# Joining partial-sum units, moving query projections out of the prologue, and re-spreading side work of an attention kernel

## The edit

- Two R2 units of 512 columns (2 heads x 256) become one of 1024: rows 4n+1 and 4(7-n)+1 share a score bank and an exponential. There were 8 per pair over seven pairs, and are 4.
- The prologue computes pair 0's queries for groups 0 and 7 only; the other six become fill groups of pair 0. Values and router of the last group come behind the scores of step 0. The load of the query weights of pair 1 waits for the last of the six.
- The E groups lie 4, 4, 4, 4 over pairs 0 to 3 (they lay 3, 4, 5, 4).
- In a step in which a value block begins, the step's fill stands just ahead of that block (except where the block is the step's first and a group starts); before, fill was first only where a group ended.

```diff
-        if m2 == m:
-            c1.append(unit("R2", p, m, n=n))
+        if m2 == m and n < 4:
+            c1.append(unit("R2", p, m, n=n, k=7 - n))
...
     if p == 0:
-        ffn = [Group("E", 0, b) for b in range(3)]
-        return (nx[:6] + [Group("T", 0, 0)] + nx[6:8] + nx[10:12] + ffn[:1] + nx[8:10] + nx[12:14] + ffn[1:2]
-                + nx[14:20] + ffn[2:] + nx[20:])
+        q0 = [Group("Q", 0, n) for n in (1, 6, 2, 5, 3, 4)]
+        ffn = [Group("E", 0, b) for b in range(4)]
+        return (q0[:2] + nx[:6] + [Group("T", 0, 0)] + nx[6:8] + q0[2:] + nx[10:12] + ffn[:1] + nx[8:10] + nx[12:14] + ffn[1:2]
+                + nx[14:18] + ffn[2:3] + nx[18:20] + ffn[3:] + nx[20:])
     if p in (1, 2, 3):
-        b0 = (3, 7, 12, 16)
+        b0 = (4, 8, 12, 16)
         ffn = [Group("E", 0, b) for b in range(b0[p - 1], b0[p])]
         return merge_even(q4 + nx, ffn)
...
+
+        self.fill_pos = {}
+        for b in range(0, self.NS, 2):
+            here = self.fill[b]
+            starts = any(x == 0 for g, x in here)
+            ends = any(x + 1 == QUANTA[g.kind] for g, x in here)
+            pv = self.pvs.get(b, [])
+            new = [y for y, (u, key, first, end) in enumerate(pv) if first]
+            if new and (new[0] > 0 or not starts):
+                self.fill_pos[b] = new[0]
+            elif ends and not starts:
+                self.fill_pos[b] = 0
+            else:
+                self.fill_pos[b] = len(pv)
...
         for g in self.groups:
-            dve.append((self.g_end[g] + (1.3 if self.g_end[g] in self.fill_first else 1.9), "evac", g))
-            if g.kind == "Q":
+            b = self.g_end[g]
+            at, n_pv = self.fill_pos[b], len(self.pvs.get(b, []))
+            dve.append((b + (1.9 if at == n_pv else 1.6 if at else 1.3), "evac", g))
+            if g.kind == "Q" and g.p > 0:
...
+        act.append((2.5, "v0", 7))
...
-                kq = kk = kv = 2.0
+                kq = self.g_end[Group("Q", 0, 4)]
+                kk = kv = 2.0
...
@@ -757,29 +773,38 @@
                 e.wait_ge(sem["a_ex"], b - 1)
             for u in here:
                 self.tensor_scores(e, u).then_inc(sem["p_qk"], 1)
-            if b in PLAN.fill_first:
-                for g, x in PLAN.fill.get(b, ()):
-                    self.tensor_fill(e, g, x)
-            for u, key, first, end in PLAN.pvs.get(b, ()):
-                if first and PLAN.block_no[key] >= 1:
-                    e.wait_ge(sem["v_pve"], PLAN.block_no[key])
-                elif first:
-                    e.wait_ge(sem["v_lg"], 1)
-                e.wait_ge(sem["a_ex"], u + 1)
-                if first and key == (5, 4, "F", 15):
-                    e.wait_ge(sem["g_y"], 32)
-                if u in PLAN.mask_no:
-                    e.wait_ge(sem["v_mk"], PLAN.mask_no[u] + 1)
-                self.tensor_pv(e, u, first, end).then_inc(sem["p_pv"], 1)
-            if b not in PLAN.fill_first:
-                for g, x in PLAN.fill.get(b, ()):
-                    self.tensor_fill(e, g, x)
+            if b == 0:
+                self.tensor_v0(e, 7)
+                self.tensor_router(e, range(28, 32))
+            pv = PLAN.pvs.get(b, [])
+            for y in range(len(pv) + 1):
+                if y == PLAN.fill_pos[b]:
+                    for g, x in PLAN.fill[b]:
+                        self.tensor_fill(e, g, x)
+                if y < len(pv):
+                    self.tensor_values(e, *pv[y])
+
+    def tensor_values(self, e, u, key, first, end):
+        sem = self.sem
+        if first and PLAN.block_no[key] >= 1:
+            e.wait_ge(sem["v_pve"], PLAN.block_no[key])
+        elif first:
+            e.wait_ge(sem["v_lg"], 1)
+            e.wait_ge(sem["a_v0"], 8)
+        e.wait_ge(sem["a_ex"], u + 1)
+        if first and key == (5, 4, "F", 15):
+            e.wait_ge(sem["g_y"], 32)
+        if u in PLAN.mask_no:
+            e.wait_ge(sem["v_mk"], PLAN.mask_no[u] + 1)
+        self.tensor_pv(e, u, first, end).then_inc(sem["p_pv"], 1)
 
     def tensor_need(self, e, p, m):
 
         sem = self.sem
         need = []
-        if p > 0:
+        if p == 0:
+            need += [Group("Q", 0, t // 4) for t in super_tiles(m) if Group("Q", 0, t // 4) in PLAN.g_no]
+        else:
             if m == 0:
                 need += [Group("K", p, n) for n in range(8)] + [Group("V", p, n) for n in range(8)]
...
@@ -788,8 +813,9 @@
             e.wait_ge(sem["v_fe"], max(PLAN.g_no[g] for g in need) + 1)
             s0 = PLAN.first_of[(p, m)]
             assert all(PLAN.g_end[g] < s0 for g in need)
-        elif m == 0:
-            e.wait_ge(sem["a_q0"], 24)
...
+            e.wait_ge(sem["a_z0"], 2)
             e.wait_ge(sem["v_ev"], 32)
             e.wait_ge(sem["v_n2"], 1)
 
...
@@ -817,29 +843,41 @@
                     e.wait_ge(sem["dWk"], 16)
                     e.wait_ge(sem["dWq"], 16)
                     e.wait_ge(sem["dWv"], 16)
-                for x, (col, bank) in enumerate(((1, s.RG[2][:, 0:512]), (0, s.RG[2][:, 512:1024]))):
-                    if n >= 1:
-                        e.wait_ge(sem["a_q0"], 3 * n - 2 + x)
+                if n >= 1:
+                    e.wait_ge(sem["a_k0"], n)
+                for ct in range(8):
+                    mm = e.matmul(s.RG[2][:, 0:512], s.WS[:, 1024 + ct * 128:1024 + ct * 128 + 128],
+                                  s.xnT[:, ct * 4096 + n * 512:ct * 4096 + n * 512 + 512],
+                                  start=(ct == 0), stop=(ct == 7), skip_group_check=True)
+                mm.then_inc(sem["p_k0"], 1)
+                if n in (0, 7):
+                    if n == 7:
+                        e.wait_ge(sem["a_z0"], 1)
                     for ct in range(8):
-                        mm = e.matmul(bank, s.WS[:, col * 1024 + ct * 128:col * 1024 + ct * 128 + 128],
+                        mm = e.matmul(s.RG[2][:, 512:1024], s.WS[:, ct * 128:ct * 128 + 128],
                                       s.xnT[:, ct * 4096 + n * 512:ct * 4096 + n * 512 + 512],
                                       start=(ct == 0), stop=(ct == 7), skip_group_check=True)
-                    mm.then_inc(sem["p_q0"], 1)
-                if n >= 1:
-                    e.wait_ge(sem["a_q0"], 3 * n)
-                for t in range(4):
-                    for ct in range(8):
-                        mm = e.matmul(s.FB[:, t * 128:t * 128 + 128],
-                                      s.xnT[:, ct * 4096 + (4 * n + t) * 128:ct * 4096 + (4 * n + t) * 128 + 128],
-                                      s.WS[:, 2048 + ct * 128:2048 + ct * 128 + 128],
-                                      start=(t == 0 and ct == 0), stop=(t == 3 and ct == 7),
-                                      skip_group_check=True)
-                mm.then_inc(sem["p_q0"], 1)
+                    mm.then_inc(sem["p_z0"], 1)
+                if n < 7:
+                    self.tensor_v0(e, n)
                 if n == 3:
                     e.wait_ge(sem["v_snn"], 1)
                     self.tensor_router(e, range(16))
-                elif n > 3:
+                elif 3 < n < 7:
                     self.tensor_router(e, range(4 * n, 4 * n + 4))
+
+    def tensor_v0(self, e, n):
+
+        s, sem = self, self.sem
+        if n >= 1:
+            e.wait_ge(sem["a_v0"], n)
+        for t in range(4):
+            for ct in range(8):
+                c0 = ct * 4096 + (4 * n + t) * 128
+                mm = e.matmul(s.FB[:, t * 128:t * 128 + 128], s.xnT[:, c0:c0 + 128],
+                              s.WS[:, 2048 + ct * 128:2048 + ct * 128 + 128],
+                              start=(t == 0 and ct == 0), stop=(t == 3 and ct == 7), skip_group_check=True)
+        mm.then_inc(sem["p_v0"], 1)
 
     def tensor_router(self, e, tiles):
         s, sem = self, self.sem
@@ -881,6 +919,7 @@
             parts.append((384, 128, s.QT, (4 * x.n + 2) * 128, KT, (4 * x.n + 3) * 128))
         else:
             parts.append((0, 256, s.QT, (4 * x.n + 1) * 128, KT, (4 * x.n + 2) * 128))
+            parts.append((256, 256, s.QT, (4 * x.k + 1) * 128, KT, (4 * x.k + 2) * 128))
         for c0, w, sta, s0, mov, m0 in parts:
             for h in range(2):
                 mm = e.matmul(bank[:, h * 512 + c0:h * 512 + c0 + w],
@@ -1147,16 +1188,16 @@
         e.wait_ge(sem["a_ex"], u + 1)
         eb = s.eb(u)
         if x.kind == "C":
-            cells = [(0, 512, x.i)]
+            cells = [(0, 512, x.i, x.n)]
         elif x.kind == "R1":
-            cells = [(0, 384, 4 * x.n), (384, 128, 4 * x.n + 2)]
+            cells = [(0, 384, 4 * x.n, x.n), (384, 128, 4 * x.n + 2, x.n)]
         else:
-            cells = [(0, 256, 4 * x.n + 1)]
-        for c0, w, i in cells:
+            cells = [(0, 256, 4 * x.n + 1, x.n), (256, 256, 4 * x.k + 1, x.k)]
+        for c0, w, i, n in cells:
             for h in range(2):
                 a = eb[:, h * 512 + c0:h * 512 + c0 + w // 2]
```

(39 more changed lines are left out.)

## The program it belongs to

```python
xn = layernorm(x)                          # x: 8 x 4096 x 1024, no affine part
# branch s: 16 heads of 64; softmax over ALL keys, the causal mask is applied after it
Q, K, V = xn @ Wq, xn @ Wk, xn @ Wv
alpha = softmax(Q @ K.T / sqrt(64))
s = where(causal, alpha, 0) @ V
# branch g: router over 8 experts, one causal head of 128
logits = normed(xn) @ normed(sim) - sigmoid(gates)
m = (logits > 0), with the top 2 where none is;  rw = softmax of the kept logits
q, k, v = sum_e m[t,e] * (xn @ proj_e)     # for q_proj, k_proj, v_proj
attn = causal_softmax(q @ k.T / sqrt(128)) @ v
g = silu(sum_e (m * rw)[t,e] * (attn @ o_proj_e))
out = x + s * g
```

## Where the time went without the edit

| what | value |
|---|---|
| median of 3 runs (lowest, highest) | 2202.3 us (2198.2, 2207.84) |
| profiled execution, its own time | 2195.53 us |
| its span on the slowest core | 2193.8 us |
| ScalarE busy / TensorE busy / VectorE busy | 2054.5 / 1921.3 / 1447.2 us |
| exponentials, 2176 of them: busy, idle before | 1972.9 us, 90.2 us (64.0 of it ended by score matmuls) |
| chain that ended last, by engine | TensorE 58%, ScalarE 20%, issue 14%, VectorE 5% |
| 20 to 60 us: VectorE busy | 8.2 of 10, then 4.6 to 4.9 of each 5 us |
| 60 to 80 us: TensorE busy | 5.00, 4.95, 5.00, 4.95 of each 5 us |
| first score matmul, first exponential | 96.9 us, 97.4 us |
| 95 to 110 us: ScalarE busy | 3.33, 2.45, 3.57 of each 5 us |
| value matmuls waiting for VectorE to empty their bank (to RAW, AO), 1200 to 2195 us | 5.5, 8.5 us |

### Its profile

One profiled execution on the slowest core, in us unless ns is written; L12 is line 12 of the kernel. 1 busy time (PEld: TensorE's weight loads), 2 busy tenths in 40 slices (PEclk: granted clock), 3 DMA queues, 4 the chain that ended last, 5 costly groups with the idle time before them and its releaser, 6 DMA issues.

```text
span 2193.8 us, 67747 instructions; the slowest of 8 cores (2182.7 to 2193.8 us)
## 1 busy us (share of the span) xinstructions
PE 1921.3 (88%) x24014; PEld 1157.4 (53%) x24214; DVE 1447.2 (66%) x5198; ACT 2054.5 (94%) x2288; POOL 130.3 (6%) x162
## 2 busy tenths in 40 slices
PE   5889888999899998999899999997778778898886
PEld 3645554566566664566445554455544444455454
DVE  7567776677676776777677776774444557766563
ACT  4699999999999999999999999998999999999898
POOL 0200000000000000000112222120000000000000
PEclk9999999999999999999999999999999999999997
DMA  8670010001110010101500000012000012179885
GB/s 244 117 77 16 16 21 11 19 16 21 21 21 14 16 31 12 19 17 21 50 12 4 7 12 11 4 16 37 12 9 4 26 37 78 62 230 278 235 269 179
DMA packets 131238, 126.23 MB, mean 58 GB/s; under 512 B 90720, under 2 KB 107360, under 8 KB 130912
## 3 DMA queue, kind: packets, MB, share of 16 engines
q1 hardware_dynamic: 79840, 107.21, 16.3%
q0 software_dynamic: 51072, 14.68, 6.9%
HBM read 103.85 MB, written 32.70 MB: 62 GB/s over the span
## 4 chain that ended last, share of the span: by engine, by line
PE 58%; ACT 20%; issue 14%; DVE 5%; DMA 1%; DVEq 1%; ACTq 0%; POOLq 0%; SPq 0%; POOL 0%
PE RG L886 20%; ACT EB L1365 19%; PE PVB L937 11%; PE FB L967 6%; PE FB L997 5%; PE FB L1007 4%; PE FB L974 3%; PE FB L991 3%; PE FB L993 3%; DVE EB L1160 2%; PE RG L865 1%; DMA EW<-x 1%; PE RG L824 1%; DVE XM L1045 1%; DMA MB<-mT 0%
## 5 line engine op out<-in xcount | busy, mean ns | idle before, releaser
L1365 ACT ACTIVATE EB<-RG 128x1024 bf16<-128x1024 f32 (+2 forms) x2176 | 1972.9, 1042 | 90.2 <-PE RG L886 64.0
L1160 DVE SCALAR_TENSOR_TENSOR EB<-EB 128x256 bf16<-128x256 bf16 (+3 forms) x1904 | 703.6, 418 | 165.1 <-ACT EB L1365 162.9
L886 PE MATMUL RG<-QT,KTb 64*128 64x256 bf16 (+1 forms) x2688 | 240.4, 275 | 72.1 <-ACT EB L1365 66.6
L937 PEld LDWEIGHTS PVB<-VAb,EB 128*128 128x128 bf16 x5216 | 204.9, 99 | 125.8 <-issue 102.8
L886 PE MATMUL RG<-QT,KTa 64*128 64x256 bf16 (+1 forms) x2176 | 208.0, 271 | 65.1 <-ACT EB L1365 59.7
L937 PE MATMUL PVB<-VAb,EB 128*128 128x65 bf16 (+1 forms) x5216 | 248.6, 189 | 12.0 <-issue 4.4
L937 PEld LDWEIGHTS PVB<-VAa,EB 128*128 128x128 bf16 x4224 | 177.2, 99 | 124.1 <-issue 101.5
L967 PE MATMUL FB<-xnT,WS 128*128 128x512 bf16 x805 | 228.5, 390 | 13.1 <-issue 4.2
L991 PE MATMUL FB<-XM,EW 128*128 128x256 bf16 x1024 | 239.2, 273 | 0.7 <-DVE VAb L1246 0.6
L993 PE MATMUL FB<-XM,EW 128*128 128x256 bf16 x1024 | 239.0, 272 | 0.0
L937 PE MATMUL PVB<-VAa,EB 128*128 128x65 bf16 (+1 forms) x4224 | 222.0, 194 | 9.5 <-DVE MT L1176 4.2
(11 more groups left out here) (133 smaller groups left out, 1679.9 us busy)
## 6 DMA issues: line engine op xcount, KB each, us to landing
EW<-x SPq DMA_DIRECT2D x32, 512.0 KB, 5.9
XM<-wT SPq DMA_DIRECT2D x32, 512.0 KB, 5.1
MB<-mT SPq DMA_DIRECT2D x16, 512.0 KB, 3.7
g_sp<-EW SPq DMA_DIRECT2D x32, 256.0 KB, 3.9
s_sp<-S SPq DMA_DIRECT2D x112, 64.0 KB, 1.7
KTa<-x SPq DMA_DIRECT2D x16, 448.0 KB, 6.3
VAa<-s_sp SPq DMA_DIRECT2D x32, 224.0 KB, 6.9
WS<-g_sp SPq DMA_DIRECT2D x32, 224.0 KB, 7.0
```

The lines of the kernel that those rows point to most:

```text
L886: mm = e.matmul(bank[:, h * 512 + c0:h * 512 + c0 + w], sta[64 * h:64 * h + 64, s0:s0 + 128], mov[64 * h:64 * h + 64, m0:m0 + w], start=Tr ...
L937: mm = e.matmul(s.PVB[:, o:o + w], sta, V[:, v0:v0 + w], start=(first and y == 0), stop=(end and y + 1 == len(todo)), skip_group_check=True)
L1160: op = e.scalar_tensor_tensor(a, a, 1.0, b, ALU.mult, ALU.add, accum_out=s.PART[:, col:col + 1])
L1365: e.activation(s.unit_cols(u, s.eb(u)), s.unit_cols(u, s.RG[u % 3][:, :]), AF.Exp, scale=(SC_FFN if x.kind == "F" else SC_MAIN)).then_inc( ...
```

## Forecast, written ahead of the run

ScalarE's exponentials were taken to bound the kernel; joining 5.6, prologue 5, pair 0 -4, pair 2 6 and fill 1.5 sum to 14 us less, 2188 us, range 2176 to 2203.

## Measured

Run time went down by 0.61%.

| what | before | after |
|---|---|---|
| median of 9 runs each | 2202.3 us | 2194.12 us |
| profiled execution, span | 2195.53, 2193.8 us | 2194.12, 2192.3 us |

The medians include executions in which one die ran at a lower clock; the ratio leaves them out: after / before is 0.9939, 95% interval 0.9921 to 0.9956. That is 0.61% or 13.4 us of 2202.3, and the interval spans 9.7 to 17.4 us. The forecast was 2188 us in a range of 2176 to 2203, faster. The profiled execution of before lies near the low end of its kernel's times (later executions went from 2192.72 up to 2214.41 where no die was slowed) and that of after is the longest of its five (2184.19 to 2194.12). The two spans alone show only 1.5 us of the gain, so the stretches are compared one by one.

What follows compares the result with a forecast made beforehand.

Steps and rivals of the forecast that it cites:

- the joining: All pairs' ScalarE path: 56 short exponentials become 28 long ones, 5.6 us less, all of it on the path.
- Prologue: End of the prologue: six query halves taken out, four (6.8 us) behind about 58 us; 5 us expected to arrive.
- routing work on VectorE holds the first value product: Prologue's end: moving last values and router brings little, since the first value product's mask waits behind routing work on VectorE.
- Pair 0: Pair 0's stretch: six query groups and one E group add some 24 us of TensorE work; about +4 us.
- pair 2: Pair 2's stretch, with five E groups and 11.1 us of ScalarE idle before: gives back about 6 us.
- the scaling of pair 0's idle by quanta: Pair 0, given 48 and 64 more quanta, lies between its former ScalarE idle of 4.0 us and pair 2's 11.1.
- Fill ahead of value blocks: At new value blocks: fill ahead hides VectorE's emptying of the bank, 1 to 2 us less, 1.5 in the sum.
- The rival: Pair 0 becomes TensorE-bound, 22 us shows as ScalarE idle, pair 2 gives back only 2: 2212 us; chance of slower 0.08.

## Looking back

### Why the prediction was right, and where its terms were not

**The main cause.** The kernel became 13.4 us faster (9.7 to 17.4) because 56 exponentials of 512 columns became 28 of 1024. Put into the kernel before by itself, that part gives 0.9925 of its time (0.9899 to 0.9950), 16.5 us, as much as the whole change, whose ratio is 0.9939. All other parts together add nothing that the run times can show. (A unit below is one bank of scores with its one exponential; the kernel works through some 260 to 300 units for each of its head pairs 0 to 7.)

**The size of that term was wrong.** The prediction gave the joining 5.6 us, as 28 x (2 x 634 - 1067) ns from the mean lengths of the two forms. Those lengths overlap with the next exponential: from start to start the unhindered distance is 0.477 us for 512 columns and 0.904 for 1024 in the trace of before, so ScalarE's own saving is only 28 x (2 x 0.477 - 0.904) = 1.4 us. The page "ScalarE: Activation LUTs" of the Trainium skill, section "What ACT_TABLE_LOAD costs", gives 186 ns plus 0.833 ns a column, with an overlap of about 93 ns between neighbours; the slope agrees ((904 - 477) / 512 = 0.834 ns), the overlap does not (its formula gives 1039 ns for 1024 columns, and 904 were measured from start to start, 135 less). The rest came from waits. Before, the exponential behind a short one started not 0.477 but 0.675 us after it in the mean, and we read this as the work of the other engines around it (scores, value products and sums) not coming sooner. The test for this is a kernel with the 56 short exponentials padded to 1024 columns: 24 us more for ScalarE, and the kernel took only 5.3 us longer (1.0024, 1.0005 to 1.0042). From there, taking away 28 of the then 56 long ones, 25.3 us, should leave a gain of 25.3 - 5.3 = 20 us (16 to 24) over the kernel before; joined units alone measured 16.5 (11.0 to 22.2). Which of TensorE's or VectorE's work binds beside a short unit was not separated.

**Prologue, 5 us forecast, none arrived.** The prediction held TensorE to be the limit from 58 us on and let four of the six query projections taken out shorten the prologue. That step failed: with TensorE relieved, the last normalised tile came no earlier (85.3 us, 84.5 before, mean of the cores), and TensorE waited longer for such tiles on every core (20.6 to 25.1 us, 17.4 to 21.7 before). Keys and queries ended 1.5 us earlier, the first exponential 3.3 us (98.8 to 95.5), the rest of it because the last values and router now stand behind the first scores. The eleventh exponential was not earlier (111.6 to 111.9). The forecast that the routing work on VectorE holds the first value product was right: its mask started at 104.5 us in the mean (104.4 before), and ScalarE stood 4.29 us for it on the slowest core. Putting the move back made no measurable difference (0.9953, 0.9927 to 0.9979, against 0.9939 for the full change).

**Pair 0, 4 us forecast, 13.1 in the trace; pair 2, 6 forecast, 11.6.** Both signs were right, both sizes were too small, and they nearly cancel. The even spread of the expert groups alone measures 1.0006 (0.9983 to 1.0029), with pair 2 8.8 us shorter and pair 0 11.0 longer. The step that failed is the scaling of pair 0's idle by quanta (equal portions of side work on TensorE) between two pairs: pairs 1 and 3 carry 448 quanta in 241.5 us, and pair 0 took 253.1 with 434. What costs is also where the work lies. With joined units, the even spread and the new place of the fill, but the queries left in the prologue, the first expert group starts at unit 52 instead of 60, before the broadcast of the token masks has landed; VectorE stood 3.84 us for it and ScalarE 4.94 behind it, and 7.0 us of pair 0's 9.0 us excess lie there. With the first group moved 10 units later pair 0 fell from 250.4 to 244.0 us and the kernel from 0.9953 to 0.9912 (0.9890 to 0.9933). In the full change, however, the group starts at unit 72, its first masked product does not wait for the broadcast, and pair 0 still takes 255.2 us. Of this excess 3.6 us lie in the first ten exponentials and 2.9 in units 60 to 70, where ScalarE waits 2.6 us once on VectorE; the rest is spread over the pair, and no run isolates it.

**Fill ahead of value blocks, 1.5 us forecast.** Alone it measures 0.9975 (0.9949 to 1.0000). That agrees with the forecast and with several times as much.

**The rival**, pair 0 bound by TensorE at 2212 us, did not come true: pair 0 lost 13 us, not 22, and the joined units more than paid for it.

**The total was near by luck.** The sum of 14 us came close to the measured 13.4 because the joining, valued 11 us too low, and pair 2, valued 5.6 too low, made up for the prologue, valued up to 5 too high, and pair 0, valued 9 too high. What was right in the mechanism is that ScalarE's exponentials bound the kernel and that fewer of them would shorten it.

### What to carry to other kernels

Price an instruction of the bounding engine by its distance from start to start, and before crediting a short one, ask whether the engines that feed it can go faster in that step; padding it to full length is a cheap test, and here showed that about four fifths of its saving was lost (5.3 us of 24 remained, 1.1 to 9.2). When work is moved earlier, look at what its first instruction waits for on each in-order engine, since a few us of a late DMA there stop everything queued behind it. Compare stretches core by core when two profiled executions differ less than the executions of one kernel do.

### What was not expected of the hardware

- Two exponentials of 1024 columns, 1067 ns each in the profile, start 904 ns apart; of 512 columns, 634 ns and 477 ns. The mean length in a group's row overstates the engine's time by about 160 ns an instruction, and busy times of two forms that alternate cannot be added.
- A VectorE wait of 3.84 us at one DMA landing stopped ScalarE for 4.94 us, although ScalarE needs nothing from that DMA.
- On the slowest core of both kernels TensorE's granted clock falls to its lower level, 1.2 GHz, soon after the start of the exponentials: it is 0.50 of full speed from 100 to 105 us before, behind 5 us in which TensorE was busy 2.72, and from 105 to 110 us after, behind 5 us in which it was busy 0.61 and the clock 0.71.
